# Last tile of two fused layers: centred rows, head pairs, and comparisons shared with GpSimd

## The edit

`h_b` and `h_2` are only centred before they are turned; the scale is multiplied in later (at the gate, in the exponential, on the row minima). Dl of the last tile is done in two pairs of head chunks, each with score and output banks of its own. ScalarE instead of VectorE copies the two larger probability rows. GpSimd makes the comparisons of tile 5. The filler work is put in another order: fewer `out0` before the indices, more behind them, and `keep_awake` goes from 12 to 6.

```diff
+
+        PAIRED, TURNED = 2 * (NT - 1), NT - 1
+        S_PAIR, O_PAIR = ((s_even, s_odd), (o_b, m0)), (s_even, s_odd)
+        ahead_pool_s, tie_s = sems("ahead_pool_s tie_s")
+        minus_r = sb("minus_r", [P, 1])
...
+            pool.wait_ge(b2_rstd, both(NT))
+            nc.gpsimd.tensor_scalar(minus_r[:, :], rstd_2[:, 1:2], -1.0, None, ALU.mult).then_inc(b2_rstd, 1)
...
+            t5 = 5
+            pool.wait_ge(row_sb, 2)
+            pool.wait_ge(f_prob, 1)
+            nc.gpsimd.tensor_scalar(ties[:, t5, :], prob_row[:, t5 * P:(t5 + 1) * P], r_prob[:, t5:t5 + 1], None,
+                                    ALU.is_equal).then_inc(tie_s, 1)
+            nc.gpsimd.tensor_scalar(ahead[:, t5, 0:(t5 + 1) * P], prob_row[:, 0:(t5 + 1) * P], r_prob[:, t5:t5 + 1],
+                                    None, ALU.is_lt)
+            nc.gpsimd.tensor_scalar(ahead[:, t5, (t5 + 1) * P:T - P], prob_row[:, (t5 + 1) * P:T - P],
+                                    r_prob[:, t5:t5 + 1], None, ALU.is_le)
+            pool.wait_ge(tie_s, 1)
+            nc.gpsimd.tensor_tensor(ties[:, t5, :], ties[:, t5, :], before[:, :], ALU.mult).then_inc(ahead_pool_s, 1)
             pool.wait_ge(x3_s, NT)
             nc.gpsimd.tensor_tensor(b20_x[:, NT - 1, :], rows_all[:, NT - 1, D:2 * D], b20_b[:, :], ALU.add).then_inc(b20_x_s, 1)
...
+
+            def exp_pair(h):
+                act.wait_ge(dl_low, PAIRED + 3 * h + 3)
+                if h == 0:
+                    act.wait_ge(dl_tmm, both(NT - 1))
+                    act.wait_ge(b2_rstd, both(NT) + 1)
+                for par in range(2):
+                    for c in range(2 * h, 2 * h + 2):
+                        last = nc.scalar.activation(probs[:, par, c, :], chunks(S_PAIR[h][par])[:, c, :], ACT.Exp,
+                                                    bias=low[:, par, c:c + 1], scale=minus_r[:, :],
+                                                    accum_out=wsum[:, par, c:c + 1])
+                last.then_inc(dl_exp, 1)
+
+            def turned_pair(h):
+                act.wait_ge(dl_tmm, PAIRED + h + 1)
+                nc.scalar.copy(probs_t[:, :, 2 * h:2 * h + 2, :],
+                               chunks(t_bank[h]).rearrange("p (a c) n -> p a c n", a=2)).then_inc(dl_tsb[0], 1)
...
-            exp_half(0, dl_low, dl_tmm, NT - 1, dl_exp, NT)
-            exp_half(1, dl_low, dl_tmm, NT - 1, dl_exp, NT)
+            exp_pair(0)
+            exp_pair(1)
+            turned_pair(0)
+            out_of_psum(prob_row[:, 0:4 * P], o_a[:, :], row_mm, row_sb, 1)
+            turned_pair(1)
+            out_of_psum(prob_row[:, 4 * P:(NT - 1) * P], m1[:, 0:(NT - 5) * P], row_mm, row_sb, 2)
+            out_of_psum(pair(att_bt, 0), pair(chunks(O_PAIR[0]), 0), ob_mm, ob_sb, NT)
+            out_of_psum(pair(att_bt, 1), pair(chunks(O_PAIR[1]), 1), ob_mm, ob_sb, NT + 1)
             hidden0(3)
-            turned(0, dl_tmm, dl_tsb, NT)
             hidden0(4)
-            turned(1, dl_tmm, dl_tsb, NT)
             hidden0(5)
             hidden0(6)
-            out_of_psum(att_bt[:, :, :], chunks(o_b), ob_mm, ob_sb, NT)
-            hidden0(7)
             out_of_psum(ht_all[:, (NT - 1) * P:T], t_even[:, 0:P], ct_mm, ct_sb, NT)
             out_of_psum(lg_all[:, NT - 1, :], t_odd[:, 0:E], cl_mm, cl_s, NT)
...
+                else:
+                    V.tensor_scalar(lg[:, 0, :], y[:, D:D + E], gate[:, 0:1], r, ALU.subtract, ALU.mult).then_inc(g_less, 1)
+                    V.scalar_tensor_tensor(out=ybe[:, :], in0=y[:, 0:D], scalar=r, in1=be_b[:, :], op0=ALU.mult,
+                                           op1=ALU.add).then_inc(y_s, 1)
...
+
+            def centred(dst, src, mv, mv_s, done, n):
+                dve.wait_ge(mv_s, both(n))
+                V.tensor_scalar(dst, src, mv[:, 0:1], None, ALU.subtract).then_inc(done, 1)
+
+            centred(h_b[:, :], x1[:, :], mv_b, b_mv, b_h, NT)
+            dve.wait_ge(b_rstd, both(NT))
+            gate_choice(NT, o_a[:, 0:D + E], rstd_b[:, 1:2])
+            gate_result(NT, o_a[:, 2 * P:2 * P + E])
+            centred(h_2[:, :], x2[:, :], mv_2, b2_mv, b2_h, NT)
             dve.wait_ge(x3_mm, NT - 1)
             dve.wait_ge(xb2_s, NT - 1)
             V.tensor_tensor(rows_all[:, NT - 2, D:2 * D], m0[:, 0:D], xb2[:, :], ALU.add).then_inc(x3_s, 1)
-            normed(h_2[:, :], x2[:, :], mv_2, rstd_2, b2_rstd, b2_h, NT)
             dve.wait_ge(x3_s, NT - 1)
             stats(rows_all[:, NT - 2, D:2 * D], stat_c, mv_c, c_mv, NT - 1)
             normed(rows_all[:, NT - 2, 0:D], rows_all[:, NT - 2, D:2 * D], mv_c, rstd_c, c_rstd, c_h, NT - 1)
-            probabilities(1, 0, NT - 1)
-            lowest(dl_mm, dl_low, dl_exp, NT - 1, NT)
-
-            copy(prob_row[:, 0:4 * P], o_a[:, :], row_mm, row_sb, 1)
-            divide(0, dl_exp, dl_rec, dl_w, NT, 1.0)
-            copy(prob_row[:, 4 * P:(NT - 1) * P], m1[:, 0:(NT - 5) * P], row_mm, row_sb, 2)
-            divide(1, dl_exp, dl_rec, dl_w, NT, 1.0)
+
+            def lowest_pair(h):
+                dve.wait_ge(dl_mm, TURNED + h + 1)
+                if h == 0:
+                    dve.wait_ge(dl_exp, both(NT - 1))
+                for par in range(2):
+                    V.tensor_reduce(low[:, par, 2 * h:2 * h + 2], chunks(S_PAIR[h][par])[:, 2 * h:2 * h + 2, :], AX.X,
+                                    ALU.min).then_inc(dl_low, 1)
+                dve.wait_ge(dl_low, PAIRED + 3 * h + 2)
+                V.tensor_scalar(low[:, :, 2 * h:2 * h + 2], low[:, :, 2 * h:2 * h + 2], rstd_2[:, 1:2], None,
+                                ALU.mult).then_inc(dl_low, 1)
+
+            def divide_pair(h):
+                dve.wait_ge(dl_exp, PAIRED + h + 1)
+                V.reciprocal(rsum[:, :, 2 * h:2 * h + 2], wsum[:, :, 2 * h:2 * h + 2]).then_inc(dl_rec, 1)
+                dve.wait_ge(dl_rec, PAIRED + h + 1)
+                V.tensor_tensor(probs[:, :, 2 * h:2 * h + 2, :], probs[:, :, 2 * h:2 * h + 2, :],
+                                rsum[:, :, 2 * h:2 * h + 2].unsqueeze(3).broadcast_to([P, 2, 2, P]),
+                                ALU.mult).then_inc(dl_w, 1)
+
+            dve.wait_ge(b2_rstd, both(NT))
+            probabilities(1, 0, NT - 1, low_between=lambda: lowest_pair(0))
+            lowest_pair(1)
+            divide_pair(0)
+            divide_pair(1)
             choices(1, 0, NT - 1)
             dve.wait_ge(row_sb, 2)
             dve.wait_ge(f_prob, 1)
             ranks_before(0)
             ranks_before(1)
-            ranks_before(2)
             dve.wait_ge(x3_mm, NT)
             dve.wait_ge(xb2_s, NT)
             V.tensor_tensor(rows_all[:, NT - 1, D:2 * D], m0[:, 0:D], xb2[:, :], ALU.add).then_inc(x3_s, 1)
             dve.wait_ge(x3_s, NT)
             stats(rows_all[:, NT - 1, D:2 * D], stat_c, mv_c, c_mv, NT)
+            ranks_before(2)
+            normed(rows_all[:, NT - 1, 0:D], rows_all[:, NT - 1, D:2 * D], mv_c, rstd_c, c_rstd, c_h, NT)
             ranks_before(3)
-            normed(rows_all[:, NT - 1, 0:D], rows_all[:, NT - 1, D:2 * D], mv_c, rstd_c, c_rstd, c_h, NT)
-            ranks_before(4)
-            probabilities(2, NT - 1, NT, rank=5)
-            choices(2, NT - 1, NT, rank=5)
+            probabilities(2, NT - 1, NT, rank=4)
+            choices(2, NT - 1, NT, rank=4)
             ranks_before(6)
 
+            dve.wait_ge(f_prob, 2)
+            V.tensor_scalar(ahead[:, NT - 1, 0:T - P], prob_row[:, 0:T - P], r_prob[:, NT - 1:NT], None, ALU.is_lt)
             dve.wait_ge(row_sb, 3)
-            dve.wait_ge(f_prob, 2)
-            V.tensor_scalar(ahead[:, NT - 1, :], prob_row[:, :], r_prob[:, NT - 1:NT], None, ALU.is_lt)
+            V.tensor_scalar(ahead[:, NT - 1, T - P:T], prob_row[:, T - P:T], r_prob[:, NT - 1:NT], None, ALU.is_lt)
             tied(NT - 1)
...
+            def turn_pair(h):
+                pe.wait_ge(dl_w, PAIRED + h + 1)
+                for par in range(2):
+                    for c in range(2):
+                        last = turn(chunks(t_bank[h])[:, 2 * par + c, :], probs[:, par, 2 * h + c, :], ident[:, :])
+                last.then_inc(dl_tmm, 1)
+
+            def weigh_pair(h):
+                pe.wait_ge(dl_tsb[0], TURNED + h + 1)
+                for c in range(2 * h, 2 * h + 2):
+                    for par in range(2):
+                        last = mm(chunks(O_PAIR[h])[par * DH:(par + 1) * DH, c, :], vl[:, 2 * c + par, :], probs_t[:, par, c, :],
+                                  start=(c == 2 * h), stop=True, skip_group_check=True)
+                last.then_inc(ob_mm, 1)
+
+            pe.wait_ge(ob_sb, NT - 1)
+            for c in range(C):
+                for par in range(2):
+                    rows = slice(par * DH, (par + 1) * DH)
+                    last = mm(chunks(S_PAIR[c // 2][par])[:, c, :], ql[rows, c, :], kl[rows, c, :], start=True, stop=True)
+                if c % 2:
+                    last.then_inc(dl_mm, 1)
             pe.wait_ge(f_prob, 1)
```

(131 more changed lines are left out.)

## The program it belongs to

```python
x = x + L0_xattn(layernorm(x), ctx)      # 8 heads, two crossed softmaxes
x = x + L0_ffn(layernorm(x))             # top-1 gate, capacity 128 by order of arrival, y = h @ We + be
x = x + L1_xattn(layernorm(x), ctx)      # "dl": softmax(q k^T / 8) v, then Wo, + bo
x = x + L1_ffn(layernorm(x))             # 8 experts 128 -> 512 -> 128

# routing of L1_ffn, over all 1024 tokens
probs = softmax(tokens @ router_w.T)
top1_idx, top1_prob = argmax(probs), max(probs)
order = lexsort((-top1_prob, top1_idx))          # rank of a token within its expert, by probability
keep = rank < 160                                # the others go to expert 0
```

## The kernel as it stood

| what | value |
|---|---|
| time, median of 3 runs | 246.87 us (246.35 to 247.63) |
| profiled execution: time, span | 246.56 us, 244.8 us |
| busy: TensorE, VectorE, ScalarE, GpSimd | 222.4, 172.6, 141.6, 75.8 us |
| chain that ended last, by engine | TensorE 45%, VectorE 17%, issue 17%, GpSimd 6%, ScalarE 6% |
| 196 to 202 us: TensorE, VectorE, ScalarE, GpSimd busy | 5.88, 5.33, 2.48, 1.23 us of 6.00 |
| 202 to 209 us: the same | 5.48, 6.15, 2.04, 0.14 us of 7.00 |
| 209 to 218 us: TensorE busy, granted clock | 9.00 us of 9.00, 0.81 of full speed |
| 226 to 237 us: TensorE busy, granted clock | 10.81 us of 11.00, 1.00 |
| a normalization on VectorE at 185.36 us, GpSimd idle | 0.35 us |
| eight matmul instructions of `join_heads` at 198.78 us, on the chain | 0.91 us |
| first gather starts on GpSimd | 212.77 us |

### Profiler output for the unedited kernel

How to read it: one execution, slowest core, us unless ns; L and a number is a source line. 1 busy time by engine, 2 the same in 40 slices (tenths; PEclk the granted TensorE clock), 3 DMA queues, 4 the chain that set the end, 5 groups by cost and what they waited for, 6 DMA issues and landing times.

```text
span 244.8 us, 5967 instructions
## 1 busy us (share of the span) xinstructions
PE 222.4 (91%) x1994; PEld 179.6 (73%) x1994; DVE 172.6 (71%) x521; ACT 141.6 (58%) x573; POOL 75.8 (31%) x171
## 2 busy tenths in 40 slices
PE   7976979999999999999999999999777998999990
PEld 2745956977987797798779879978645587869980
DVE  2358388779878977987897798789554889513340
ACT  2157187657668875766786576678762743005630
POOL 4001133024421512442151244213216210175453
PEclk9999999999999999999999999999999999799997
DMA  4990040021003002100300120000000000153000
GB/s 133 328 288 9 0 110 3 0 67 44 24 1 107 0 21 55 52 21 0 107 0 21 42 65 21 0 1 3 21 3 21 1 4 21 44 146 94 17 31 27
DMA packets 14096, 11.97 MB, mean 49 GB/s; under 512 B 1461, under 2 KB 11496, under 8 KB 14080
## 3 DMA queue, kind: packets, MB, share of 16 engines
q1 hardware_dynamic: 12960, 9.97, 13.4%
q0 software_dynamic: 752, 1.64, 2.5%
q10 hardware_dynamic: 368, 0.16, 0.3%
HBM read 9.73 MB, written 2.15 MB: 49 GB/s over the span
## 4 chain that ended last, share of the span: by engine, by line
PE 45%; DVE 17%; issue 17%; POOL 6%; ACT 6%; SPq 4%; DMA 2%; POOLq 0%; DVEq 0%; ACTq 0%
PE m L946 10%; PE t_odd L964 4%; PE o_a L982 4%; ACT probs L479 3%; PE s_even L958 3%; PE m L950 3%; POOL rstd_b L348 3%; PE t_even L1347 3%; DVE probs L653 2%; DMA x_in<-in_x_dram 2%; PE m L993 2%; DVE low L641 2%; PE s_odd L1181 2%; PE t_even L1005 2%; DVE h_b L630 1%
## 5 line engine op out<-in xcount | busy, mean ns | idle before, releaser
L479 ACT ACTIVATE probs<-s_even,low 128x128 f32<-128x128 f32 x96 | 34.1, 376 | 11.0 <-DVE low L641 11.0
L479 ACT ACTIVATE probs<-s_odd,low 128x128 f32<-128x128 f32 x96 | 34.6, 401 | 0.0
L946 PE MATMUL m<-xc_t,wk 128*128 128x128 f32 x192 | 27.1, 284 | 1.2 <-DVE q L727 0.9
L946 PEld LDWEIGHTS m<-xc_t,wk 128*128 128x128 f32 x192 | 23.2, 191 | 5.1 <-issue 3.2
L653 DVE SCALAR_TENSOR_TENSOR probs<-probs,alpha,rsum 128x512 f32<-128x512 f32 x32 | 24.3, 761 | 1.1
L950 PE MATMUL m<-wv,xc_t 128*128 128x512 f32 x48 | 24.6, 594 | 0.0
L479 ACT ACTIVATION_READ_ACCUMULATOR probs<-s_odd,low 128x1 f32 x96 | 23.1, 240 | 0.0
L479 ACT ACTIVATION_READ_ACCUMULATOR probs<-s_even,low 128x1 f32 x96 | 20.6, 214 | 0.0
L958 PE MATMUL s_even<-k,q 64*128 64x128 f32 x128 | 18.4, 284 | 2.1 <-ACT probs L479 1.5
L958 PEld LDWEIGHTS s_even<-k,q 64*128 64x128 f32 x128 | 15.4, 187 | 5.2 <-issue 3.5
L964 PE MATMUL t_odd<-ident,probs 128*128 128x128 f32 x96 | 14.8, 276 | 4.2 <-DVE probs L653 3.5
(11 more groups left out here) (263 smaller groups left out, 552.8 us busy)
## 6 DMA issues: line engine op xcount, KB each, us to landing
w<-in_L_ffn_W_dram SPq DMA_DIRECT2D x16, 256.0 KB, 3.1
rows_dram<-rows_all SPq DMA_DIRECT2D x8, 128.0 KB, 1.7
wq<-in_L_xattn_Wq_dram SPq DMA_DIRECT2D x3, 256.0 KB, 5.6
wk<-in_L_xattn_Wk_dram SPq DMA_DIRECT2D x3, 256.0 KB, 6.0
wv<-in_L_xattn_Wv_dram SPq DMA_DIRECT2D x3, 256.0 KB, 6.7
x_in<-in_x_dram SPq DMA_DIRECT2D x8, 64.0 KB, 1.8
out_dram<-acc SPq DMA_DIRECT2D x2, 256.0 KB, 2.8
ctx_in<-in_ctx_dram SPq DMA_DIRECT2D x7, 64.0 KB, 1.9
```

The source lines that it names most:

```text
L479: last = nc.scalar.activation(probs[:, par, c, :], chunks(s_bank[par])[:, c, :], ACT.Exp, bias=low[:, par, c:c + 1], scale=-1.0, accum_out ...
L946: last = mm(chunks(bank)[:, c, :], w[:, c * P:(c + 1) * P], src, start=True, stop=True)
```

## Forecast, written ahead of the run

The last tile's VectorE, TensorE and ScalarE chain, ending in the ranks, was taken as the bound. Indices 1.8 us earlier, 0.4 us taken back behind them: 246.87 - 1.8 + 0.4 gives about 245.4 us, range 243.8 to 247.0 us.

## On the chip

The edit cost 1.1% of the run time.

The changed kernel took 250.00 us (median of 4, 248.19 to 250.12), the kernel before 246.61 us; the ratio is 1.0107, with an interval of 1.0067 to 1.0147: it is slower, by about 1%. The profiled execution took 250.12 us, its span is 248.4 us (246.56 and 244.8 us before).

A forecast was written before the change was run, and what follows sets the result against it.

The forecast's parts named there:

- the tiles behind the indices: Between indices and first gathered rows: four output tiles and six fillers take 6.5 us in place of 6.1, costing 0.4 us.
- strongest counter-case: Behind the indices: clock low through all 32 output instructions, 2 us more; GpSimd costs 0.5 us more; ends near 247.6 us.
- the slower side: Whole kernel: the outcome of being slower by over 0.5%, given a chance of 0.12.
- the last residual row 2 us earlier: Last tile, residual row at 199.72 us that waited for TensorE: about 2 us earlier, all gains counted.
- 0.5 us of idle VectorE: Last tile: ScalarE brings the probability rows later, idling VectorE for 0.5 us, already counted in the 2 us gain.
- GpSimd's contention: Last tile's ranks: GpSimd's comparisons slow VectorE, for which 0.3 us is taken off the gain.
- relief for VectorE: Last tile's ranks: without tile 5 VectorE saves 0.61 us and the two smaller comparisons, about 1 us.
- centring before the turn: Last tile, both turns: GpSimd's power leaves the way; counted 0.4 us at the first, 0.2 to 0.4 us more at the second.

## Looking back

### Why the prediction was wrong

The prediction was 245.4 us (243.8 to 247.0), faster; the kernel took 250.0 us, slower by 1.07%. The main cause is TensorE's clock, which the new order of the work lets fall to its half level (1.2 of 2.4 GHz) for nearly 7 us near the scores and again for nearly 7 us behind the ranks (in the kernel before once, for 3 us). The last tile took 2.83 us longer than before. Filling the pauses near the scores gave back 1.33 us of this by itself, and the longer second fall costs an estimated 0.7 us more (worked out below), so the clock is about 2 us of it. With edits that only fill or reorder work, so that the clock stays at 1.00 from 178 to 219 us, and with tile 5's comparisons back on VectorE (alone worth 0.15 us), the last tile took 3.39 us less, 0.56 us below the kernel before, and the kernel 246.68 us, a ratio of 0.9961 (0.9932 to 0.9990) to the kernel before, which took 247.71 us beside it.

- **Missed: the first fall.** The prediction took away a matmul group that stood behind the last tile's scores (`hidden0(3)`) without asking what TensorE does there instead. It stands still for 1.25 us, waiting for the probabilities, which VectorE now finishes behind the first pair's minima (before, TensorE was busy for 7.63 of the 8 us from 190 us on); the clock falls to 0.50 at 191 us, still within this pause, and returns after 197 us. Turns that take 0.63 us before take 1.09 us, and a 512-column pair 1.92 us in place of about 1.0 us. Eleven filler matmuls in the pauses held the clock and alone brought the first comparison 1.33 us forward and the ratio to the kernel before from 1.0107 to 1.0032 (248.44 us). The Trainium skill ("TensorE: Matmul & The Clock Gate", What's actually happening) says that idleness throttles the engine to half its clock and activity releases it; this trace agrees, with 0.50 from the pause on and 1.00 when it was filled.
- **Mis-sized: the tiles behind the indices.** The prediction gave 32 output instructions 3.3 us at the lowered and 1.8 us at the full clock, and 0.4 us more in all than before. They took 6.03 us, nearly all at the lowered clock, and the way from the index cast to the first gathered rows grew by 1.39 us (5.62 to 7.01 us). The prediction named this as its strongest counter-case, the clock low throughout, but gave the slower side 0.12. With two of the four tiles moved ahead of the ranks' end and the fillers doubled the clock did not fall there and the way was 4.64 us. Twice the 2.05 us that 16 instructions then took, less their overlap, is about 4 us: an estimated 2 us of the 6.03 are the clock. In the kernel before the clock cost about 1.3 us there (3.34 - 2.05). So an estimated 0.7 us of the 1.39 us are the clock; the other 0.7 us are the work moved there, 16 output instructions (about 2 us) for six fillers (2.75 - 1.46 us).
- **Wrong: the last residual row 2 us earlier.** It came 0.10 us later (22.11 us behind the first attention's residual row, before 22.01 us), and 1.22 us earlier with the clock held. The rest of the gap is the exponentials: with the scale read per row one takes 0.46 us in place of 0.37 us, and with a constant scale there and in the row minima that row came another 0.72 us earlier and the whole tile was 0.76 us shorter. That kernel leaves out the layer norm's factor; with the factor in the exponential no run brought the row more than 1.23 us forward. The prediction also allowed 0.5 us of idle VectorE for ScalarE's later probability rows: it was 0.54 us with the clock held, but 1.86 us in the changed kernel. The Trainium skill ("ScalarE: Activation LUTs", What ACT_TABLE_LOAD costs) gives about 93 ns for each operand read per partition; the trace agrees, with 0.09 us.
- **Mis-sized: GpSimd's contention.** The prediction allowed 0.3 us against about 1 us of relief for VectorE. First to last comparison took 11.34 us before and 11.23 us after; with tile 5 back on VectorE, 11.07 us. So the relief is used up: the tile costs VectorE about 1.0 us (206.34 to 207.33 us in that run), and contention cost that and 0.16 us more. The Trainium skill ("SBUF — State Buffer", SBUF: two separate sides) has GpSimd and VectorE share a port pair that one holds for a whole instruction; the slow rows fit, but VectorE's 384 columns ended at 204.47 us, inside GpSimd's span to 205.57 us, so here it was slowed and not held to the end (GpSimd's spans are rough).
- **Right: centring before the turn.** Both turns came sooner behind the first attention's residual row: 2.56 to 1.96 us and 8.05 to 7.11 us. The first exponential started 1.18 us sooner (13.58 to 12.40 us). The pauses that followed gave this back: the first comparison came 1.51 us later.

Not shown: why the second fall lasted 3 us in the kernel before and nearly 7 us after. In the idlest 2 us ahead of it TensorE was busy for 1.22 us in the kernel before (from 207 us on) and 0.97 us in the changed one (from 209 us on), but with the fillers at the scores it was 0.96 us (from 208 us on), and that fall lasted 3 us again. Not shown either is how much of the first one hangs on the second pause (0.83 us, ahead of the first turn), since the fillers stood in both. The half clock near 20 us that some executions have is ahead of everything that was changed, and its cause was not tried.

### What to carry to other kernels

Before a filler is moved, ask what TensorE does in the place that it leaves: here a pause of 1.25 us, with one of 0.83 us behind it, cost 1.33 us, more than the 1.18 us that had been gained up to it, since TensorE ran at half speed for nearly 7 us. A gain on a chain of engines is worth only what the next wait leaves of it: with the probability rows copied by VectorE again the first comparison started 0.62 us sooner, and a 0.63 us wait for TensorE took it back. And work handed to GpSimd beside a busy VectorE should be counted at its price in VectorE's slower rows, which here was the whole relief.

### What was not expected of the hardware

Three comparisons handed to GpSimd cost VectorE about as much as they saved: its row of 384 columns took 1.05 us in place of 0.41 us. GpSimd needed 2.37 us for 768 columns that VectorE compares in 0.61 us. An exponential with its scale in a tile took 0.46 us, with a constant 0.37 us. And more work on TensorE made the kernel faster: eleven matmuls of no use, 1.9 us less in the last tile.
